# Routing stage of a fused two-layer block: ranks in four steps, slots ahead of the second weights, one shared product and one shared block ahead of the routing

## The edit

In `ranks` the equality, its product with the lower-index mask and the addition become one comparison with `is_ge` and one predicated copy of it into the entries where the mask is set. The mask is ready after 13 steps. The product of slice 0 is computed ahead of the routing, and the SiLU of slice 0 ahead of the sigmoid. TensorE computes gate and up of slice 3 before it waits for the mask. The weights of the second choice are worked out behind the slots; GpSimd waits for `e_ids`, which comes after them, before it copies them.

```diff
--- before.py
+++ after.py
@@ -43,7 +43,7 @@
 GROUPS = TILES0 // TG
 assert GROUPS * TG == TILES0
 SCALE0 = 2.5
-MASK_STEPS = 15
+MASK_STEPS = 13
 ROUTING_STEPS = MASK_STEPS + 6 + 4 + 9 + 4
 
 
@@ -685,9 +685,13 @@
                 shared_gate(2, kk)
             for kk in range(KD):
                 shared_raise(2, kk)
+            for kk in range(KD):
+                shared_gate(3, kk)
+            for kk in range(KD):
+                shared_raise(3, kk)
 
             def shared_up(b):
-                for n in range(b * FS0, (b + 1) * FS0):
+                for n in range(max(b * FS0, 4), (b + 1) * FS0):
                     for kk in range(KD):
                         shared_gate(n, kk)
                     for kk in range(KD):
@@ -1447,8 +1451,6 @@
                 act.wait_ge(ln_turned, g + 3)
                 act.activation(turned_place(0, 0, g), turned_from(0, 0, g), ACT.Copy).then_inc(ln_kept0, 1)
                 act.activation(turned_place(0, 1, g), turned_from(0, 1, g), ACT.Copy).then_inc(ln_kept1, 1)
-            act.wait_ge(*s_logits)
-            act.activation(sig0[:].rearrange("p t e -> p (t e)"), bank[7][:, 0:NT * (NH + E0)], ACT.Sigmoid).then_inc(act_once, 1)
             def shared_silu(n):
                 rows = SROWS[n % FS0]
                 act.wait_ge(m_gate, n + 1)
@@ -1456,7 +1458,10 @@
                     act.wait_ge(m_h, n - 2)
                 act.activation(sg0[0:rows, n % 3, :], bank[2 * (n % 3)][0:rows], ACT.Silu).then_inc(m_silu, 1)
 
-            for n in range(3):
+            shared_silu(0)
+            act.wait_ge(*s_logits)
+            act.activation(sig0[:].rearrange("p t e -> p (t e)"), bank[7][:, 0:NT * (NH + E0)], ACT.Sigmoid).then_inc(act_once, 1)
+            for n in range(1, 3):
                 shared_silu(n)
             act.wait_ge(*s_counts)
             act.activation(counts[:], bank[6][:, 0:1].to_broadcast([P, P]), ACT.Copy).then_inc(act_once, 1)
@@ -1972,6 +1977,7 @@
                 dve.wait_ge(m_up, n + 1)
                 dve.tensor_tensor(hT0[0:rows, n // FS0 % 2, n % FS0, :], bank[2 * (n % 3) + 1][0:rows], sg0[0:rows, n % 3, :], ALU.mult).then_inc(m_h, 1)
 
+            shared_product(0)
             dve.wait_ge(*s_sig)
             steps = 0
 
@@ -1990,9 +1996,8 @@
                 gt = r_gt[:, :, 0:n * n].rearrange("p t (i j) -> p t i j", i=n)
                 eq = r_eq[:, :, 0:n * n].rearrange("p t (i j) -> p t i j", i=n)
                 step(dve.tensor_tensor(gt, over(v, n, 0), over(v, n, 1), ALU.is_gt))
-                step(dve.tensor_tensor(eq, over(v, n, 0), over(v, n, 1), ALU.is_equal))
-                step(dve.tensor_tensor(eq, eq, lt[:].unsqueeze(1).to_broadcast([P, NT, n, n]), ALU.mult))
-                step(dve.tensor_tensor(gt, gt, eq, ALU.add))
+                step(dve.tensor_tensor(eq, over(v, n, 0), over(v, n, 1), ALU.is_ge))
+                step(dve.copy_predicated(gt, lt[:].bitcast(U32).unsqueeze(1).to_broadcast([P, NT, n, n]), eq))
                 step(dve.tensor_reduce(r_rank[:, :, 0:n], gt, AX.X, ALU.add))
 
             s8 = sig0[:, :, NH:NH + E0]
@@ -2013,13 +2018,14 @@
             step(dve.reciprocal(r_den[:], r_den[:]))
             step(dve.tensor_tensor(r_w[:], r_w[:], r_den[:].unsqueeze(2).to_broadcast([P, NT, E0]), ALU.mult))
             step(dve.tensor_scalar(r_w[:], r_w[:], SCALE0, None, ALU.mult))
-            shared_product(0)
 
             of_rank = r_gt[:, :, 0:E0]
-            for k in range(TOP0):
+
+            def weights_of(k):
                 step(dve.scalar_tensor_tensor(of_rank, r_rank[:], float(k), r_w[:], ALU.is_equal, ALU.mult))
                 step(dve.tensor_reduce(w1st[:] if k else xnr[:, :, D], of_rank, AX.X, ALU.add))
 
+            weights_of(0)
             shared_product(1)
             dve.wait_ge(*s_places)
             total = bank[6][:, 2 * P:2 * P + E0]
@@ -2035,6 +2041,7 @@
                 step(dve.scalar_tensor_tensor(of_rank, r_rank[:], float(k), r_slot[:], ALU.is_equal, ALU.mult))
                 step(dve.tensor_reduce(slotf[:, :, k], of_rank, AX.X, ALU.add))
             dve.tensor_copy(slots[:], slotf[:]).then_inc(e_slots, 1)
+            weights_of(1)
 
             past = r_gt[0:1].rearrange("p t e -> p (t e)")[:, 0:TILES0 * E0].rearrange("p (j e) -> p j e", e=E0)
             step(dve.tensor_tensor(r_end[:], r_base[:], r_tiles[:], ALU.add))
@@ -2685,6 +2692,7 @@
             for half, sent in enumerate((e_first, e_second)):
                 those = range(half * SENT_HALF, (half + 1) * SENT_HALF)
                 pool.wait_ge(sent, 16 * SENT_HALF)
+                pool.wait_ge(e_ids, 1)
                 pool.tensor_copy(xnr[:, those.start:those.stop, D], w1st[:, those.start:those.stop]).then_inc(e_sent, 1)
                 pool.wait_ge(e_sent, half + 1)
                 for t in those:
```

## What the kernel has to compute

```python
x = x + _L0_attn_ref(xn, ...) + _L0_ffn_ref(xn, ...)
xn = _layernorm(x, axis=-1)
x = x + _L1_attn_ref(xn, ...) + _L1_ffn_ref(xn, ...)

# inside _L0_ffn_ref
scores = jax.nn.sigmoid(x2d @ rw.T)
sfc = scores + bias[None, :]
grp = sfc.reshape(T, NG, E // NG)
group_scores = jnp.sum(jax.lax.top_k(grp, 2)[0], axis=-1)
grp_idx = jax.lax.top_k(group_scores, TOPK_G)[1]
...
masked = jnp.where(score_mask > 0, sfc, 0.0)
topk_idx = jax.lax.top_k(masked, TOP_K)[1]
topk_w = jnp.take_along_axis(scores, topk_idx, axis=1)
topk_w = topk_w / (jnp.sum(topk_w, axis=-1, keepdims=True) + 1e-20)
...
out = routed + _mlp(x, shared_gate_w, shared_up_w, shared_down_w)
```

## The kernel as it stood

| what | value |
|---|---|
| time, median of 3 runs | 1746.81 us (1745.84 to 1748.26) |
| the profiled execution: its time, its span | 1745.76 us, 1744.0 us |
| busy share of TensorE, VectorE, ScalarE, GpSimd | 95%, 84%, 69%, 63% |
| chain of waits by engine | PE 84%, DVE 9%, ACT 4%, POOL 2% |
| granted TensorE clock 30 to 36, 36 to 42, 42 to 44, 44 to 46, 46 to 48 us | 1.00, 0.67, 0.50, 0.77, 1.00 |
| ScalarE: sigmoid of the logits; next table load; first SiLU | 29.58 us; 30.09 us; 31.38 us |
| TensorE: gate and up of slice 2 | 32.04 us, 1.88 us; 33.76 us, 1.88 us |
| TensorE: gate of slice 3, of slice 4; first down product | 42.37 us, 47.14 us; 54.01 us |
| VectorE: mask ready; last step of the second weights, 0.29 us | 39.83 + 0.23 us; 43.39 us |
| VectorE: slots written; tile experts written; product of slice 2 | 47.09 us, 0.18 us; 48.59 us, 0.17 us; 48.69 us |
| GpSimd: first and last sending | 48.20 us; 88.08 us, 0.96 us |

### Profiler output for the unedited kernel

How to read it: one execution, slowest core, us unless ns; L and a number is a source line. 1 busy time by engine, 2 the same in 40 slices (tenths; PEclk the granted TensorE clock), 3 DMA queues, 4 the chain that set the end, 5 groups by cost and what they waited for, 6 DMA issues and landing times.

```text
span 1744.0 us, 41708 instructions
## 1 busy us (share of the span) xinstructions
PE 1661.8 (95%) x14092; PEld 1222.9 (70%) x14092; DVE 1466.7 (84%) x3684; ACT 1203.3 (69%) x2911; POOL 1102.9 (63%) x1149
## 2 busy tenths in 40 slices
PE   7999899999999999999999999999987689999889
PEld 5577567777777777777777777777765566777667
DVE  5322599999999999999999999999996799989963
ACT  2134477777777777777777777777773489888863
POOL 1600067777777777776666666666666578878851
PEclk9999999999999999999999999999998799999999
DMA  9433310111110101100101010001002000000023
GB/s 315 159 94 113 107 32 23 38 32 27 31 36 21 40 21 37 30 24 25 27 15 30 15 27 24 18 24 27 15 9 61 1 1 2 1 2 2 1 79 105
DMA packets 66098, 73.85 MB, mean 42 GB/s; under 512 B 10975, under 2 KB 54767, under 8 KB 65775
## 3 DMA queue, kind: packets, MB, share of 16 engines
q1 hardware_dynamic: 62919, 63.92, 12.7%
q0 software_dynamic: 3072, 8.65, 1.5%
HBM read 55.45 MB, written 17.10 MB: 42 GB/s over the span
## 4 chain that ended last, share of the span: by engine, by line
PE 84%; DVE 9%; ACT 4%; POOL 2%; issue 1%; DMA 0%; SPq 0%; DVEq 0%; POOLq 0%
PE banks L777 20%; PE banks L936 7%; PE banks L804 4%; PE banks L812 4%; PE banks L891 3%; PE banks L910 3%; PE banks L820 3%; PE banks L849 3%; PE banks L742 3%; PE banks L857 3%; PE banks L1071 2%; PE banks L863 2%; PE banks L856 2%; PE banks L992 2%; PE banks L761 2%; PE banks L902 2%
## 5 line engine op out<-in xcount | busy, mean ns | idle before, releaser
L777 PE MATMUL banks<-xnT,hw 128*128 128x512 f32 x768 | 414.4, 623 | 2.5 <-DVE cv L2087 2.5
L2143 DVE CAST_PREDICATED MM<-lmask,banks 128x512 bf16<-128x512 uint32 x384 | 272.6, 710 | 36.6 <-PE banks L857 32.7
L2087 DVE SCALAR_TENSOR_TENSOR cv<-banks,hc,cv 128x510 f32<-128x510 f32 (+2 forms) x384 | 284.7, 742 | 5.5 <-ACT cv L1490 0.8
L1554 ACT ACTIVATE T<-banks 128x256 bf16<-128x256 f32 x384 | 149.3, 389 | 151.9 <-PE banks L849 151.6
L2751 POOL TENSOR_TENSOR X<-X,yrow 128x512 f32<-128x512 f32 x128 | 163.2, 1276 | 66.8 <-ACT yrow L1586 66.7
L2715 POOL TENSOR_TENSOR kn<-nsum,half_pos 128x4 f32<-128x4 f32 x64 | 65.5, 1024 | 143.8 <-DVE nsum L2112 143.8
L857 PEld LDWEIGHTS banks<-MM,T 128*128 128x128 bf16 x1536 | 104.0, 98 | 65.4 <-issue 47.5
L856 PEld LDWEIGHTS banks<-T,MM 128*128 128x128 bf16 x1280 | 99.2, 97 | 64.8 <-ACT T L1554 63.2
L936 PE MATMUL banks<-ho,OT 128*128 128x256 f32 x512 | 142.8, 402 | 0.6 <-ACT OT L1573 0.6
L849 PEld LDWEIGHTS banks<-MM,Gb 128*128 128x128 bf16 x1536 | 84.1, 98 | 84.2 <-issue 43.7
L2087 DVE SCALAR_TENSOR_TENSOR cv<-banks,hcv,cv 128x510 f32<-128x510 f32 (+2 forms) x192 | 141.4, 736 | 1.5 <-ACT cv L1490 1.3
(11 more groups left out here) (320 smaller groups left out, 4822.3 us busy)
## 6 DMA issues: line engine op xcount, KB each, us to landing
MM<-in_eye SPq DMA_DIRECT2D x64, 256.0 KB, 2.7
slot_rows<-zeros SPq DMA_DIRECT2D x1, 5304.0 KB, 20.5
xs<-slot_rows SPq DMA_DIRECT2D x13, 408.0 KB, 4.0
slot_out<-ye SPq DMA_DIRECT2D x13, 384.0 KB, 2.7
hw<-in_hw SPq DMA_DIRECT2D x16, 256.0 KB, 3.5
wT<-in_winit SPq DMA_DIRECT2D x8, 384.0 KB, 4.4
wgu<-in_wgu SPq DMA_DIRECT2D x1, 2816.0 KB
w1c<-in_ew SPq DMA_DIRECT2D x16, 176.0 KB
```

What stands on the lines that cost most here:

```text
L777: ins = pe.matmul(PROJ[t][:], hw[:, kk, t, :], xnT[:, kk, u.b * BLK:(u.b + 1) * BLK], start=(kk == 0), stop=(kk == KD - 1))
L1554: act.activation(strips(T1[:].rearrange("p i t -> p (i t)"), LEVELS[lv], 0, 1), grams_bank(u)[:, 0:TILES * 64].rearrange("p (k e) -> p k e ...
L2087: dve.scalar_tensor_tensor(o, y, taps_of(t)[:, TAPS - 1 - i:TAPS - i], o, ALU.mult, ALU.add).then_inc(dve_conv, 1)
L2143: dve.copy_predicated(dst, m, ps).then_inc(dve_mm, 1)
```

## Timing with the edit

About level: a run takes 0.19% less time than it did.

The changed kernel took 1742.52 us (median of 19 runs, 1741.41 to 1747.25), the kernel before beside it 1748.13 us (19 runs, 1744.63 to 1750.93). The ratio is 0.9981, 95% interval 0.9974 to 0.9987: about 3.3 us faster. In a second series the ratio was 0.9988, interval 0.9979 to 0.9998. The two medians lie further apart (5.6 us) than the ratio says, because the times of both kernels lie in two heaps and a median jumps from one to the other. Heap against heap the change is worth 3.1 and 2.6 us; within the second series alone, 2.8 and 3.0 us.

What follows compares the result with a forecast made beforehand. Two chains meet at the routed experts; the sendings' chain was taken to limit the gain: 2.9 us plus its slack, 3.6 us in all, giving 1743.2 us, with 1741.3 to 1745.6 us holding it 8 times in 10.

Steps and rivals of the forecast that it cites:

- a gain of more than 0.2%: Whole kernel: chance 0.52 of being faster by over 0.2%, 0.42 of staying within 0.2%, 0.06 of being slower.
- the wait for the rows: Ahead of the routed experts: TensorE, there at about 90.2 us, waits some 1 to 1.5 us for xs.
- TensorE's standing still is filled by slice 3 and the clock stays up: Before the mask: slice 3 fills the 4.47 us idle time, ending near 39.0 us, and the clock should stay up.
- The first down product: On TensorE before the routed experts: it comes near 48.9 us instead of 54.01 us, 5.2 us earlier.
- The slots come 2.9 us earlier: VectorE routing: two rank steps, one shared product and two weight steps leave the path ahead of the slots, 2.9 us.
- The rival by which it costs twice as much: VectorE ranks: predicated copies take twice a product's time, 1.66 us more; part of the 1748.5 us case, no separate chance.
- The sendings shift by as much: GpSimd's sendings keep a steady pace and shift with the slots; the first xs lands 2.9 us earlier.
- The slack of the sendings' chain: Loads of xs before the experts: at most about 1.5 us to spare; slack added to 2.9 us gives 3.6 us.
- The experts and the attention behind follow unchanged: Behind the first sent rows: routed experts and attention follow unchanged, after a gain of 3.6 us in all.
- The clock behind the new wait: Ahead of the experts: the new wait lowers the clock, as the old lengthened slice 3 by 1.3 us; no separate chance.

## Review

### Why the prediction was nearly right, and what it left out

The prediction was 1743.2 us, 1741.3 to 1745.6 us; measured were 1742.52 us in the first series and 1745.46 us in a second one. It gave the most to a gain of more than 0.2%; the ratio says 0.19% in the first series (0.9981, interval 0.9974 to 0.9987), on the edge of that bound, and 0.12% in the second (0.9988), inside it. It forecast 3.6 us; the traces of two executions show 1.83 us in the first series and 3.35 us in the second at the end of the routed experts.

That the number came so near is in part luck. In the sum two errors nearly cancel: the routed experts start 4.1 us earlier and not 3.6 us, and 0.75 us, which the prediction did not have, are lost in their first tiles. And the median of the first series could as well have been that of the second, 1745.46 us, close to the upper bound.

The main cause of the measured outcome: the start of the routed experts is set by the later of two chains, TensorE's own and the one of slots, 32 sendings and the load of the sent rows. The change took about 4.95 us off the first and 2.65 us off the second up to the issue of that load; the second had 1.46 us to spare, so the experts start 4.1 us earlier. With two of the 32 sendings left out the wait for the rows went and the kernel took 1743.03 us, ratio 0.9974, against 0.9988 for the unaltered change beside it. With the product of slice 2 computed earlier, which took TensorE's wait of 1.6 us for it off TensorE's chain alone, the wait for the rows grew from 0.7 to 2.41 us and the experts started where they did. So the start of the experts is shown, in the traces. How the total time follows from it is not shown in full: with slice 3 put back, with the ranks put back to five steps, with the product of slice 2 early and with slice 3 as the only part kept, the ratio was 0.9988 to 0.9990 each time, as for the whole change in the second series (0.9988).

Point by point:

- TensorE's standing still is filled by slice 3 and the clock stays up: right. The wait of 4.47 us is gone, and the granted clock between 36 and 46 us is 1.00, where its mean was 0.67, 0.50 and 0.77 in three stretches. The first down product comes 4.98 and 4.94 us earlier in the two profiles (5.2 forecast), after a wait of 1.60 us for the product of slice 2 (about 1 us forecast). Filling most of it is what counts: with slice 3 put back, the remaining wait of 2.84 us still brought the clock down, and the experts started 3.35 us later; with slice 3 in place and the ranks in five steps, a remaining wait of 1.03 us did not. The Trainium skill says in "TensorE: Matmul & The Clock Gate", Part 1, that the throttled state is the default and activity releases it; the traces of the kernel before and of the one with slice 3 put back agree, since between 36 and 46 us the clock fell while TensorE stood still and came back while it worked.
- The slots come 2.9 us earlier: 2.8 us measured. The large predicated copy takes 1.36 us instead of the 1.23 us of a product. The rival by which it costs twice as much did not come.
- The sendings shift by as much: nearly. The load was issued 2.65 us earlier.
- The slack of the sendings' chain: mis-sized. The prediction counted 0.7 us in its sum of 3.6 us, although it had put the slack at up to 1.5 us. The first load needs 3.35 us from its issue to the first transposes, and in the kernel before, where it was issued at 60.99 us behind the start of the sigmoid and TensorE came to the rows at 65.80 us, that would have been over 1.46 us ahead of TensorE. The start moved by 4.1 us and not 3.6 us, and the wait for the rows was 0.72 and 0.68 us, where 1 to 1.5 us were forecast.
- "The experts and the attention behind follow unchanged": this is the step that failed. Where TensorE waits for the rows, the first tiles take 0.75 us longer, in all five profiles with that wait and in none of the three without it. The lost time lies in the first two pairs of transposes, which take 1.31 to 1.34 us from the start of the first to the end of the second and not 0.60 us; 0.50 us of it stands as "issue" between the pairs. The 0.35 us ahead of the first gate and up product stand in the kernel before too and add nothing. The instruction order has a load of the tile's expert number into a register between the pairs. That it was hidden before, while TensorE still worked off the down products, and is exposed behind a wait, fits the rows, and it wasn't tested by itself.
- The clock behind the new wait: it was named as the way to a slower kernel, at 1.3 us, and came in some executions only. In three of the five profiles with the wait the granted clock fell to a mean of 0.72 to 0.79 between 92 and 98 us, which cost 1.5 us; in the other two it didn't. No such fall came without the wait. What decides between them is open: it came behind waits of 0.72, 1.15 and 2.41 us, and stayed away behind waits of 0.68 and 0.70 us.

What the total shows beside this comes from further on. Behind the routing ScalarE's instructions are the same in all eight traces, so the lead of each over the kernel before, both counted from the sigmoid of the logits, can be followed instruction by instruction. It stays as it is from the start of the attention to about 1290 us (1.83 to 1.88 us and 3.35 to 3.65 us in the two profiles of the changed kernel) except at one place, and changes at two more behind:

- Between 210 and 220 us the granted clock fell to a mean of 0.83 or 0.84 in six of the eight profiles, before and changed kernel among them. With slice 3 put back and with the ranks put back it stayed at 1.00, and those two gained 1.5 us there.
- Between 1290 and 1430 us the changed kernel lost 1.40 and 1.09 us of its lead. So did the three other profiles with the ranks in four steps (1.3 us each); the two changed ones with the ranks in five steps lost nothing. The mean granted clock between 1300 and 1400 us divides them the same way, 0.80 in all five with four steps and 0.83 in all three with five. The kernel before and the second profile of the changed one:

```profile
1300.00:1400.00 100.00, 70.35 (x534) 54.24 (x533) 69.74 (x214) 45.39 (x117) 60.68 (x52) 0.83 0.09 27
```

```profile
1300.00:1400.00 100.00, 72.96 (x531) 56.19 (x530) 68.39 (x205) 43.87 (x112) 58.35 (x50) 0.80 0.09 27
```

- The last stage, from the last turned rows of the second layer's norm to the end, took 376.3 and 376.8 us in the two profiles of the changed kernel, with a granted clock of 0.83 between 1670 and 1680 us, and 375.1 to 375.3 us in the other six.

The code of these places is the same in all eight kernels. The first place follows no part of the change. The second may be an effect of it, by way of the ranks. The third came in both profiles of the whole change and in none of the others, of which one differs only by the earlier product of slice 2. Each kernel has one or two profiles, nothing was varied for these places, and what brings them about is open. Together the three places are as large as the lead that the routing gives, and they are why the total doesn't separate effects of 1 to 2 us.

### What to carry to other kernels

Where two chains meet, a gain on the one is worth at most what the other gains plus its slack, and an engine that comes to wait at the meeting point can lose time over its first instructions there (0.75 us here) and perhaps its clock (1.5 us). Shortening a standing still of TensorE pays in full only where the clock no longer falls in it: with 1.63 us less of it but the clock down, 0.75 us were left. A stage that the change doesn't touch can still add or take 1 to 1.5 us, so a gain of a few us is to be followed through the whole trace. Where times scatter by 4 us, compare moments from a common event in the traces, not spans.

### What the runs showed of the hardware that was not expected

- In a standing still of 2.84 us TensorE's clock fell as it did in one of 4.47 us: at 1.2 GHz from about 38.3 to 45.1 us with slice 3 put back, from about 38.1 to 44.9 us in the kernel before (worked out from its mean in each microsecond), so 6.8 us both times. With the ranks in five steps and slice 3 ahead of the mask, waits of 1.03 and 1.86 us in the same part of the kernel didn't bring it down.
- A predicated copy of 1024 fp32 elements per partition took 1.36 us on VectorE, a comparison of the same size 1.22 us; of 256 elements 0.44 us and 0.42 us.
- Behind a wait for the sent rows TensorE took 1.34 us over its first two pairs of 128x128 fp32 transposes, and 0.60 us where it came to them from other work.
